# Norm statistics made one stage earlier: sums and root ahead of the last residual, with new interleaving tables

## The chip, the cores and the metric

The kernel runs on one core of a Trainium2 chip. The metric is the device time in microseconds (us) of one execution. Five engines work from instruction streams of their own and meet only at semaphores: TensorE (PE), VectorE (DVE), ScalarE (ACT), GpSimd (POOL) and SyncE (SP), which issues most of the transfers.

## The reference, cut to what matters

Two transformer-like layers over x of shape 4 x 1024 x 256, each with an attention and a feed-forward part, modulated by a condition:

```python
h = _layernorm(x) * (1 + ca) + sa
x = x + ga * attn(h)          # layer 0: mamba2 (a state-space scan), layer 1: deltanet (linear attention)
h = _layernorm(x) * (1 + cb) + sb
x = x + gb * ffn(h)           # down projection, top-2 of 8 experts, shared expert, up projection, core
```

There are four norms, numbered g = 0 (before the mamba attention), 1 (before the first feed-forward part), 2 (before the linear attention) and 3 (before the second feed-forward part). Every norm is over the 256 features of a token: mean, variance, then (x - mean) / sqrt(variance + 1e-5). The change touches when norms 0 and 2 are made, not what they compute.

## The kernel before, in words

**Blocks.** The 1024 positions are cut into NBLK = 8 blocks of 128, with all four batch rows r = 0..3 of a block worked on together. State (the mamba state, the linear attention's state) passes from block to block, so each attention is a chain over blocks.

**Stages and the loop.** `walk` writes the order of work for every engine alike. A pass of its loop (`eng.Fori(1, NBLK - 1)`, six passes, i = 1..6) has two halves. In the first, `attn0(i+1)` (mamba, block i+1) runs beside the feed-forward part of layer 0 for block i and the head of that of layer 1 for block i-1. In the second, `attn1(i)` (linear attention, block i) runs beside the rest of layer 1's feed-forward part and the head of layer 0's for block i+1. Ahead of the loop stand a setup half (`attn0(0)`), a first half (`attn0(1)` beside `ffn(0, 0)`), and a half of `attn1(0)` beside the second setup; behind it `ffn(0, 7)` alone, `attn1(7)` beside `ffn(1, 6)`, and `ffn(1, 7)` alone.

**The interleaving tables.** `beside(attn, ffn, ahead)` takes a list with one count for each step of the attention (a step is what lies between two `yield`s: 23 steps of `attn0`, 32 of `attn1`): so many feed-forward slots are issued, then one attention step. All engines read the same lists, so each engine's stream is a fixed order, and an engine that waits holds up all that stands behind it. The feed-forward part has 56 slots (`FFN_SLOTS`), in this order: `down`; hidden tiles in pairs such as `(2, 3)`; `out` of a unit in four slots, one per batch row; `gates`; `norm_sums`, `norm_root`, `norm_rows` (the norm of the *other* feed-forward part, in three pieces), `turn_next`, `core`, `turn`, `up`. HEAD is the first 17 slots (to the third `out` slot of the shared expert), TAIL the other 39, and a half of the loop issues TAIL and then HEAD. The tables named in the change are AHEAD0 and AHEAD1 (first and second half of a pass), FIRST_AHEAD0, SETUP_AHEAD1 (the halves ahead of the loop) and LAST_AHEAD1 (behind it).

**A norm, on DVE.** `norm_sums` (L1020) waits for x and makes four bn_stats, four bn_aggr and variance + eps; `norm_root` (L1036) makes the reciprocal root in 12 dependent instructions on 128x4 values; `norm_rows` (L1041) applies both to x in four instructions (L1046), one per batch row, and signals each (`xn_made`). PE turns the rows (L1421), ACT scales them to hT (L751). Before the change, `attn0` and `attn1` do all three pieces in their first step. `dve_n[g]` is a chain of 15 counted steps per norm; each step makes DVE wait for its own last instruction.

**The ends of the attentions, on DVE.** The last step of `attn0` is `out_row(3)` (L1129 to L1137: it waits for PE's output product L1496, multiplies and adds into x); the last of `attn1` is the residual (L1053, L1054), which waits for PE's `out2`. Then comes the next half's first slots and norm.

**Other lines that the prediction uses.** In `attn0`, PE's L1475 turns xs and needs the row before finished by DVE (L1153); L1507 reads the state, L1513 adds to it, L1518 makes the diagonal part; DVE's scans are L1110. In the slot `turn` PE (L1714) turns the experts' sum, which needs the last weighing on DVE (L1320 of the last unit, done in slot `core`), and ACT copies it (L906) for `up` (L1721). In `attn1`, `project_v` (L1428 with `lin_w`) needs `lst_made` of the row before (DVE L1238); DVE's `am` products are L1230. The slot `gates` is PE's L1671, which needs the gates (DVE L1302) and the gelu of tile 6 (ACT L890); the shared expert's slots need ACT's copy of the turned gates (L901).

**SP.** `load_x(i + 2)` (L488) is issued once norm 1 of block i+1 has read the old x.

## Time and profile before

| | |
|---|---|
| median of 3 runs | 1825.71 us (1824.18 to 1827.39) |
| profiled execution | 1818.07 us, its span 1816.3 us |
| mean granted TensorE clock | 0.945 of full speed |
| PE busy | 1577.5 us, 87% |
| DVE busy | 1264.1 us, 70% |
| ACT busy | 735.3 us, 40% |
| POOL busy | 250.8 us, 14% |

The span is the time from the first to the last instruction of the profiled execution; 1.8 us of that execution lie outside it. Busy times overlap between engines. A matmul on f32 shows as two instructions, so a slot of one matmul is counted x2. "PEclk" is the granted TensorE clock as a share of 2.4 GHz: 0.5 is 1.2 GHz. In a timeline, square brackets give how long the engine was idle ahead of a row, and who released it.

### The profile page before, as it was taken

The numbers are of one execution on the slowest core, as the hardware profiler recorded it, in microseconds if no ns is written. First come the engines' busy times: TensorE is split into PE (matmuls) and PEld (weight loads), VectorE is DVE, ScalarE is ACT, GpSimd is POOL, SyncE is SP. The second block draws the span as 40 slices with busy tenths as digits, with TensorE's granted clock in tenths as the row PEclk, the third lists the DMA queues.
The fourth block names the chain that finished last, engine by engine and source line by source line (L and its number), as shares of the span: only waits on it lengthen the run. The fifth ranks groups of instructions, "written<-read, shape, count | busy, mean of one in ns | idle before, by whom it ended". The sixth has DMA issues, their size and how long they took to land.

```text
span 1816.3 us, 29437 instructions
## 1 busy us (share of the span) xinstructions
PE 1577.5 (87%) x10204; PEld 1115.3 (61%) x10204; DVE 1264.1 (70%) x3416; ACT 735.3 (40%) x1291; POOL 250.8 (14%) x358
## 2 busy tenths in 40 slices
PE   4776977799998899898998899998998989999968
PEld 3554654567666666556665666656665666665646
DVE  5795884588766986678765987758766887644642
ACT  0315422463444434453442634443443633434432
POOL 2150230013100230013200230003200131000000
PEclk8797987999999999999999999989998999999989
DMA  5131120012110211012110111001201111010010
GB/s 238 33 114 24 56 53 12 1 33 65 36 36 14 56 42 36 24 34 64 36 36 14 38 47 48 24 16 56 62 13 37 32 53 36 24 24 12 1 35 12
DMA packets 70271, 73.83 MB, mean 41 GB/s; under 512 B 4821, under 2 KB 63207, under 8 KB 69354
## 3 DMA queue, kind: packets, MB, share of 16 engines
q1 hardware_dynamic: 66666, 59.28, 10.2%
q0 software_dynamic: 3456, 12.58, 3.7%
q8 instruction: 92, 1.51, 0.3%
q14 instruction: 57, 0.47, 0.1%
HBM read 54.01 MB, written 5.26 MB: 33 GB/s over the span
## 4 chain that ended last, share of the span: by engine, by line
PE 63%; DVE 19%; issue 9%; ACT 6%; POOL 2%; DMA 0%; SPq 0%; DVEq 0%; POOLq 0%; ACTq 0%
PE F L1689 13%; PE F L1665 12%; PE A L1428 11%; PE F L1708 3%; PE A L1593 2%; DVE area_s L1110 2%; PE A L1584 2%; PE A L1604 2%; PE F L1692 2%; PE F L1428 2%; PE A L1496 2%; PE A L1513 1%; DVE area_s L1089 1%; PE F L1721 1%; PE A L1518 1%
## 5 line engine op out<-in xcount | busy, mean ns | idle before, releaser
L1689 PEld LDWEIGHTS F<-ffn_w,u_ring 128*128 128x128 f32 x2688 | 336.2, 194 | 94.0 <-issue 73.0
L1689 PE MATMUL F<-ffn_w,u_ring 128*128 128x128 f32 x2688 | 357.5, 280 | 21.3 <-issue 19.4
L1665 PE MATMUL F<-gl,ffn_w 128*128 128x512 f32 x672 | 335.7, 622 | 10.8 <-ACT u_ring L890 8.9
L890 ACT ACTIVATE u_ring<-F,ffn_c 128x512 f32<-128x512 f32 x336 | 225.1, 688 | 247.5 <-PE F L1665 245.7
L1665 PEld LDWEIGHTS F<-gl,ffn_w 128*128 128x128 f32 x672 | 118.5, 196 | 121.5 <-issue 86.2
L1320 DVE SCALAR_TENSOR_TENSOR fo<-F,gates,fo 128x128 f32<-128x128 f32 x448 | 125.8, 343 | 89.5 <-PE F L1689 86.1
L1428 PE MATMUL A<-hT,w_in 128*128 128x128 f32 (+1 forms) x704 | 159.6, 379 | 0.0
L709 POOL DMA_DIRECT2D x<-x x24 | 21.0, 874 | 838.5 <-DVE x L1054 656.7
L1428 PEld LDWEIGHTS A<-hT,w_in 128*128 128x128 f32 x704 | 103.7, 208 | 40.2 <-issue 40.0
L1428 PE MATMUL A<-lin_w,hT 128*128 128x512 f32 (+1 forms) x256 | 100.2, 521 | 20.3 <-DVE lst L1238 16.3
L1110 DVE TENSOR_TENSOR_SCAN area_s<-area_v,ident 128x256 f32<-128x256 f32 x96 | 94.4, 1042 | 0.0
L1428 PEld LDWEIGHTS A<-lin_w,hT 128*128 128x128 f32 x256 | 45.8, 196 | 56.0 <-issue 29.1
L861 ACT ACTIVATE tz<-A 128x512 f32<-128x512 f32 x32 | 19.1, 597 | 147.4 <-PE A L1604 147.4
L1199 DVE TENSOR_TENSOR xs<-A,rope 128x512 f32<-128x512 f32 x32 | 22.1, 692 | 72.5 <-PE A L1428 71.8
L751 ACT ACTIVATE hT<-A,mod_c 128x128 f32<-128x128 f32 x128 | 46.4, 468 | 61.7 <-PE A L1421 61.7
L1496 PE MATMUL A<-w_out,xs 128*128 128x256 f32 x256 | 63.1, 389 | 0.0
L751 ACT ACTIVATE hT<-F,mod_c 128x128 f32<-128x128 f32 x128 | 46.3, 470 | 41.2 <-PE F L1421 41.2
L1230 DVE TENSOR_TENSOR area_v<-A,upto 128x512 f32<-128x512 f32 x64 | 41.2, 685 | 30.7 <-PE A L1584 30.6
L1089 DVE SCALAR_TENSOR_TENSOR area_s<-area_v,mam_c,area_s 128x512 f32<-128x512 f32 x64 | 48.0, 751 | 18.0 <-ACT area_s L785 16.8
L1708 PE MATMUL F<-ffn_w,gh 128*128 128x256 f32 x256 | 58.6, 382 | 0.3 <-ACT hT L751 0.3
L1475 PE MATMUL A<-ident,xs 128*128 128x128 f32 x128 | 22.8, 307 | 38.0 <-DVE xs L1173 25.5
L818 ACT ACTIVATE ygq<-xs 128x512 f32<-128x512 f32 x32 | 20.2, 632 | 84.0 <-DVE xs L1153 84.0
(247 smaller groups left out, 2811.8 us busy)
## 6 DMA issues: line engine op xcount, KB each, us to landing
area_v<-decays SPq DMA_DIRECT2D x24, 512.0 KB, 3.7
x<-x POOLq DMA_DIRECT2D x24, 512.0 KB, 4.5
x<-gate_bias SPq DMA_DIRECT2D x21, 512.0 KB, 3.8
eb<-decays SPq DMA_DIRECT2D x64, 128.0 KB, 3.0
ffn_w<-in_ffn_w SPq DMA_DIRECT2D x2, 3232.0 KB, 16.3
x<-in_x SPq DMA_DIRECT2D x8, 512.0 KB, 5.1
ygq<-decays SPq DMA_DIRECT2D x8, 512.0 KB, 4.2
out<-x SPq DMA_DIRECT2D x8, 512.0 KB, 2.9
```

Of the source, the lines that this page charges most:

```text
L751: last = act.activation(hT[s][:, k, r * P:(r + 1) * P], bank[k][:, r * P:(r + 1) * P], ACT.Identity, scale=mod_c[g][:, 1, k, r:r + 1], bia ...
L890: act.activation(u[j % RING][:, :], F[j % 2][:, :], ACT.Gelu, bias=ffn_c[y][:, col:col + 1]).then_inc(u_made[y].sem, 1)
L1089: c.step(dve, blk, dve.scalar_tensor_tensor(o, src[:, :, k:k + P], w[k], o, ALU.mult, ALU.add))
L1110: last = dve.tensor_tensor_scan(seg[:, q:q + 2 * P], src[:, q:q + 2 * P], ident2[:, :], 0.0, ALU.mult, ALU.add)
L1230: dve.tensor_tensor(v3(am[k], 4), v3_(A[k][:, :], 4), bc(upto[:, :].unsqueeze(1), P, 4, P), ALU.mult).then_inc(am_made.sem, 1)
L1320: last = dve.scalar_tensor_tensor(fo[:, w], src[:, w], gates[:, r, e:e + 1], fo[:, w], ALU.mult, ALU.add)
L1428: last = pe.matmul(dst, lhs(k), rhs(k), start=(k == 0), stop=(k == KD - 1))
L1496: last = pe.matmul(bank[:, 0:D], yg_of[r][:, m, :], w_out[:, m, :], start=(m == 0), stop=(m == 3))
L1584: last = pe.matmul(A[q][:, n * D:(n + 1) * D], qkT[32 * q:32 * q + 32, 2 + n, :], qpar[32 * q:32 * q + 32, n, :, :], start=True, stop=True)
L1665: pe.matmul(F[j % 2][:, :], w[:, c0:c0 + P], gl[:, :], start=True, stop=True).then_inc(hid_raw[y].sem, 1)
L1689: last = pe.matmul(F[2 + n % 2][:, t], u[j % RING][:, t], w[:, c0:c0 + L], start=(j == js[0]), stop=(j == js[-1] and not shared))
L1708: pe.matmul(o, ghT[:, k, t], w[:, W_CORE + k * D:W_CORE + (k + 1) * D], start=(r % 2 == 0 and k == 0), stop=False, skip_group_check=True)
```

## The change

`norm` is taken apart in the attentions: with `ready` (both halves of the loop), `attn0` and `attn1` begin with `norm_rows` alone. Sums and root of norm 2 are now made at the end of `attn0`, ahead of its `out_row(3)`; those of norm 0 of block blk+2 at the end of every `attn1` but the last, ahead of the residual of its last batch row. In the sixth pass that is a norm of a block 8, which doesn't exist: SP adds 16 to the semaphore of x so that the wait is met, and the result isn't used. The chain of 15 steps is closed in `norm_root`. Five interleaving tables have new counts.

```diff
-                beside(attn0(i + 1), then(ffn(0, i, (3, i - 1), TAIL), ffn(1, i - 1, None, HEAD)), AHEAD0)
-                beside(attn1(i), then(ffn(1, i - 1, (1, i + 1), TAIL), ffn(0, i + 1, None, HEAD)), AHEAD1)
+                beside(attn0(i + 1, True), then(ffn(0, i, (3, i - 1), TAIL), ffn(1, i - 1, None, HEAD)), AHEAD0)
+                beside(attn1(i, True), then(ffn(1, i - 1, (1, i + 1), TAIL), ffn(0, i + 1, None, HEAD)), AHEAD1)
...
             middle(NBLK - 2)
+            sp.wait_ge(x_in.sem, 16 * NBLK)
+            sp.sem_inc(x_in.sem, 16)
             store(NBLK - 3)
...
-            def attn0(blk):
+            def attn0(blk, ready=False):
                 c = dve_a0
-                norm(0, blk)
+                if not ready:
+                    norm_sums(0, blk)
+                    norm_root(0, blk)
+                norm_rows(0, blk)
...
                     else:
+                        if ready:
+                            norm_sums(2, blk - 1)
+                            norm_root(2, blk - 1)
                         out_row(r)
...
-            def attn1(blk):
+            def attn1(blk, ready=False):
                 c = dve_a1
-                norm(2, blk)
+                if not ready:
+                    norm_sums(2, blk)
+                    norm_root(2, blk)
+                norm_rows(2, blk)
...
                     yield
+                    if r == B - 1 and not (isinstance(blk, int) and blk == NBLK - 1):
+                        norm_sums(0, blk + 2)
+                        norm_root(0, blk + 2)
                     dve.wait_ge(*out2_raw(blk, r))
...
-AHEAD0 = [5, 4, 5, 0, 0,
-          5, 1, 0, 6, 1, 6, 2,
-          0, 0, 2, 3, 0, 1, 3,
-          4, 5, 0, 3,
+AHEAD0 = [4, 4, 6, 0, 0,
+          5, 0, 0, 6, 2, 6, 3,
+          0, 0, 2, 2, 0, 1, 5,
+          4, 3, 0, 3,
           ]
-AHEAD1 = [1, 7, 9, 2, 0,
+AHEAD1 = [0, 8, 9, 2, 0,
           4, 3, 3, 0, 2, 0, 0,
-          3, 3, 1, 0, 2, 0, 1,
-          0, 1, 1, 0, 0, 0, 3,
-          0, 5, 5, 0, 0, 0]
-FIRST_AHEAD0 = [2, 0, 7, 4, 4,
-                1, 2, 1, 2, 1, 2, 5,
-                3, 1, 5, 1, 0, 5, 4,
-                3, 1, 1, 1,
+          2, 4, 1, 0, 2, 0, 1,
+          0, 1, 1, 0, 3, 0, 2,
+          1, 4, 3, 0, 0, 0]
+FIRST_AHEAD0 = [0, 1, 2, 3, 11,
+                0, 3, 1, 0, 4, 1, 8,
+                0, 1, 7, 0, 0, 4, 7,
+                0, 1, 1, 1,
                 ]
-LAST_AHEAD1 = [1, 3, 5, 8, 2,
-               4, 1, 0, 1, 7, 1, 1,
-               0, 2, 1, 1, 1, 0, 1,
-               2, 3, 4, 1, 2, 0, 0,
+LAST_AHEAD1 = [2, 2, 7, 4, 3,
+               4, 2, 1, 0, 8, 0, 1,
+               0, 2, 1, 0, 2, 0, 1,
+               2, 3, 4, 0, 3, 0, 0,
                0, 3, 1, 0, 0, 0]
...
-                0, 0, 0, 1, 0, 0, 0,
-                0, 0, 0, 1, 0, 0, 0,
-                1, 4, 1, 4, 2, 2]
+                0, 0, 0, 1, 0, 0, 1,
+                0, 0, 1, 0, 0, 0, 0,
+                0, 5, 1, 3, 2, 2]
```

(The last hunk is SETUP_AHEAD1.)

## Rows read from the trace of the kernel before

**Rows 1.** The page, section 4: the chain that ended last, by engine.

```profile
PE 63%; DVE 19%; issue 9%; ACT 6%; POOL 2%; DMA 0%; SPq 0%; DVEq 0%; POOLq 0%; ACTq 0%
```

**Rows 2.** Busy time of one whole loop pass (start:end; length; engines; PEclk; DMA).

```profile
775.00:983.00 208.00, 188.59 (x1249) 133.23 (x1249) 153.29 (x417) 90.45 (x160) 28.68 (x40) 0.98 0.14 37
```

**Rows 3.** Who PE waited for in that pass (total, times, longest).

```profile
PE F L1689 <- issue: 3.5, 2, 2.7
PE A L1475 <- DVE xs L1173: 2.3, 1, 2.3
```

**Rows 4.** DVE's timeline around the loop's back edge (start, duration, engine, line).

```profile
770.21 0.42 DVE L1247 TENSOR_TENSOR ygq<-A,lden 128x256 f32<-128x256 f32 x1
772.77 0.42 DVE L1053 TENSOR_TENSOR ygq<-A,gate_bc 128x256 f32<-128x256 f32 x1 [2.14 <-PE A L1428]
777.69 1.40 DVE L1028 BATCH_NORM_STATS2 stats<-x 128x6 f32<-128x256 f32 x4
...
782.13 1.38 DVE L1046 TENSOR_SCALAR area_v<-x,mv,rstd 128x256 f32<-128x256 f32 x4
```

**Rows 5.** PE's timeline behind the back edge.

```profile
775.47 0.77 PE L1689 MATMUL F<-ffn_w,u_ring 128*128 128x128 f32 x2 [2.74 <-issue]
...
787.65 1.04 PE L1421 MATMUL A<-ident,area_v 128*128 128x128 f32 x8
```

**Rows 6.** DVE's timeline at the end of attn0.

```profile
880.06 0.72 DVE L1137 TENSOR_TENSOR x<-x,ygq 128x256 f32<-128x256 f32 x1
883.69 0.48 DVE L1135 SCALAR_TENSOR_TENSOR ygq<-A,yst,gate_bc 128x256 f32<-128x256 f32 x1 [2.91 <-PE A L1496]
```

**Rows 7.** PE's timeline in the middle of attn0.

```profile
834.92 0.83 PE L1689 MATMUL F<-ffn_w,u_ring 128*128 128x128 f32 x6
835.59 3.62 PE L1708 MATMUL F<-ffn_w,gh 128*128 128x256 f32 x16
839.05 1.05 PE L1507 MATMUL A<-xs,state 128*128 128x128 f32 x8
...
842.09 1.99 PE L1721 MATMUL F<-ffn_w,gl 128*128 128x256 f32 x8 [0.69 <-ACT gl L906]
```

**Rows 8.** DVE's timeline there.

```profile
829.01 0.68 DVE L1147 TENSOR_TENSOR xs<-A,eb 128x512 f32<-128x512 f32 x1
...
839.15 1.12 DVE L1320 SCALAR_TENSOR_TENSOR fo<-F,gates,fo 128x128 f32<-128x128 f32 x4
...
847.75 0.69 DVE L1152 TENSOR_TENSOR xs<-xs,A 128x512 f32<-128x512 f32 x1 [1.51 <-PE A L1518]
```

**Rows 9.** PE's timeline near the end of attn1.

```profile
960.47 1.13 PE L1428 MATMUL A<-lin_w,hT 128*128 128x256 f32 x4 [1.73 <-DVE lst L1238]
...
961.66 0.83 PE L1689 MATMUL F<-ffn_w,u_ring 128*128 128x128 f32 x6
...
971.70 0.46 PE L1689 MATMUL F<-ffn_w,u_ring 128*128 128x128 f32 x2 [0.77 <-issue]
```

**Rows 10.** Granted clock (column behind POOL) at the back edge and in attn0.

```profile
775.00:776.00 1.00, 0.53 (x2) 0.50 (x2) 0.00 (x0) 0.00 (x0) 0.09 (x1) 0.50 0.43 82
...
781.00:782.00 1.00, 1.00 (x10) 1.00 (x10) 0.83 (x6) 0.47 (x1) 0.00 (x0) 0.88 0.07 16
823.00:825.00 2.00, 2.00 (x11) 2.00 (x10) 2.00 (x5) 1.69 (x6) 0.30 (x1) 0.50 0.00 0
```

**Rows 11.** PE's timeline in attn1(0), ahead of the loop.

```profile
325.57 1.13 PE L1428 MATMUL A<-lin_w,ygq 128*128 128x256 f32 x4 [1.61 <-ACT ygq L870]
...
336.88 1.88 PE L1665 MATMUL F<-gl,ffn_w 128*128 128x512 f32 x4
...
342.44 1.13 PE L1428 MATMUL A<-lin_w,ygq 128*128 128x256 f32 x4 [1.14 <-ACT ygq L870]
```

**Rows 12.** PE's timeline in attn0(1), ahead of the loop.

```profile
172.89 0.60 PE L1671 MATMUL F<-ident,gates 128*9 128x128 f32 x4 [1.78 <-ACT u_ring L890]
175.02 0.77 PE L1689 MATMUL F<-ffn_w,u_ring 128*128 128x128 f32 x2 [1.53 <-issue]
```

More of the change, by code:

```diff
@@ L754, in norm, with attn0 @@
                     last.then_inc(hT_made[g].sem, 1)
-            def attn0(blk):
+            def attn0(blk, ready=False):
                 yield
@@ L824, in attn0, with attn1 @@
                     yield
-            def attn1(blk):
+            def attn1(blk, ready=False):
                 yield
@@ L1040, in norm_root @@
                                                        ALU.mult))
+                chain.close()
             def norm_rows(g, blk):
-                s, chain = g % 2, dve_n[g]
+                s = g % 2
                 xg = v3(x_in_of[g], B)
@@ L1047, in norm_rows @@
                                       rstd[s][:, r:r + 1], ALU.subtract, ALU.mult).then_inc(xn_made[g].sem, 1)
-                chain.close()
             def residual(g, blk, bank, cols, r, n, tmp, chain):
@@ L1054, in residual, with attn0 @@
                 dve.tensor_tensor(x_of[g][:, w], x_of[g][:, w], tmp, ALU.add).then_inc(x_done[g + 1].sem, n)
-            def attn0(blk):
+            def attn0(blk, ready=False):
                 c = dve_a0
-                norm(0, blk)
+                if not ready:
+                    norm_sums(0, blk)
+                    norm_root(0, blk)
+                norm_rows(0, blk)
                 yield
@@ L1174, in silu, with attn1 @@
                                          ALU.add, ALU.mult).then_inc(xs_made.sem, 1)
-            def attn1(blk):
+            def attn1(blk, ready=False):
                 c = dve_a1
-                norm(2, blk)
+                if not ready:
+                    norm_sums(2, blk)
+                    norm_root(2, blk)
+                norm_rows(2, blk)
                 yield
@@ L1429, in over_d, with attn0 @@
                 return last
-            def attn0(blk):
+            def attn0(blk, ready=False):
                 yield
@@ L1530, in attn0, with attn1 @@
                     yield
-            def attn1(blk):
+            def attn1(blk, ready=False):
                 yield
```

## The prediction

> **What bounds the kernel now.** I read the page first: its chain of waits is 63% PE, 19% DVE and 9% issue [rows 1]. So PE's stream, in its fixed order, sets the time, and other engines count where PE waits for them. The busy times by stage then show a regular loop: a pass lasts 208 us with PE busy for 188.59 of them [rows 2]. PE's work isn't changed, so all that six passes can give is their some 19 us each of idle time, and what the clock takes. The table of PE's waits tells whose they are [rows 3]: 3.5 us "issue" (2.7 of it at the back edge [rows 5]), 2.3 for the last xs of the convolution, and smaller ones such as 1.73 for `lst` [rows 9]. None is a wait for the rows of norm 0 or 2. That is the main reading: the moved work is not what PE waits for.
>
> **The moved sums and root.** Their price is the distance from the first bn_stats to the rows: 782.13 - 777.69 = 4.44 us per norm [rows 4]. Ahead of attn1's last residual DVE has been idle for 2.14 us (from the end of L1247 at 770.63) [rows 4]; with 4.44 us put there the residual starts at 770.63 + 4.44 = 775.07 instead of 772.77, 2.3 us late. Ahead of out_row(3) DVE is idle 2.91 us from 880.78 [rows 6]; the residual starts at 885.2 instead of 883.69, 1.5 us late. The rows come earlier: behind attn0 at 885.2 + 0.9 = 886.1 instead of about 889.2, 3.1 us; at the back edge by about as much less whatever DVE's own jump back costs.
>
> Who feels either? PE turns the rows at 787.65 without an idle gap, 12 us behind the back edge [rows 5], since nine of its own slots stand ahead; behind attn0 there are eight, before and after. AHEAD0's new start, 4 and 4 instead of 5 and 4, lets the turning go up by one slot, but 14 slots stand ahead of the next step (the dt product) both times, and 17 in AHEAD1, so PE gets to that step at the same time. Behind the late residuals stand, on DVE, the weighing of the shared expert and the rows; PE's next need of that weighing is the `out` slots of the third unit after it, some 10 us behind the back edge. POOL's accumulate transfer of x and SP's loads behind it wait for the late residual too, and are needed half a stage later or more. I take 0 for the move itself. Bounds: -0.5 us a pass (a little of PE's wait goes) to +0.4 (the weighing behind attn0 comes just in time now). In pass six the unused norm adds 4.44 us on DVE while PE works alone on slots: 0. Without that cover it would cost 2.3 us once. SP's added wait stands behind `middle(6)` and ahead of a store; all eight x have landed by then: 0.
>
> **AHEAD1 (second half).** Old and new counts, added up, agree up to step 11, then differ by one slot of 0.7 us before a row's transposes: 0, since what follows is PE's own work. The difference is at the end: ahead of step 23 (`project_v(3)`) 46 slots instead of 43, ahead of step 27 (the attention product of row 3) 53 instead of 51, ahead of step 28 it is 56 both times. Two waits are there [rows 9]. PE waits 1.73 us for `lst` at 960.47; the three `out` slots now put in front of it are the x6 row, which holds up PE for 0.69 us (961.66 to 962.35): that much is saved. The slot `gates` now has the attention product between it and the shared expert, so that ACT's copy of the gates runs beside it: the 0.77 us "issue" ahead of 971.70 goes. Together 0.69 + 0.77 = 1.46 us. What is late next is DVE: top-two now comes before scale_qk(3) and the gates and first weighing before row 2's residual, but by my count qpar(3) is done within 0.3 us of PE's wanting it. So -1.5 us a pass; bounds 0 (ACT or DVE takes the wait over) and -2.2.
>
> **AHEAD0 (first half).** Up to step 9 the new counts only bring the two slots (16, 17) and (18, 19) behind convolution steps; DVE, which decides the wait of 2.3 us on xs [rows 3], gets the same work in the same order: 0. Then the last `out` slot (0.67 us, 834.92 to 835.59 [rows 7]) goes ahead of the state product of row 0: it delays DVE's L1147, which started at 829.01 with no idle time [rows 8], so the chain behind it is up to 0.67 us late, while PE has 0.67 us less to do later; equal. But the slots `core` and `turn` now both stand ahead of the state product of row 1 (step 14), and only `core` did. `turn` needs DVE's last weighing, which is behind three DVE operations of row 1: it ends at 839.15 + 1.12 = 840.27 [rows 8], plus the 0.67 us = 840.94. PE is through with `core` at 839.05 (the start of L1507 [rows 7]; the slot that left and the late start cancel). New wait: 840.94 - 839.05 = 1.89 us. It saves the 0.69 us wait for ACT's copy ahead of `up` [rows 7], as the state products now lie between. Net +1.2 us. Is it hidden later? The next thing that DVE waits for is PE's L1518 behind the same slots, 1.51 us idle ahead of 847.75 [rows 8], so the delay goes straight on to DVE's scans and from them to PE. Bounds: -0.7 (if the weighing is in time and only the ACT wait goes) and +1.9. The changes in steps 18 to 20 move `out` slots to places where DVE decides: 0.
>
> Sum over six passes: 6 x (-1.5 + 1.2) = -1.8 us.
>
> **Outside the loop.** SETUP_AHEAD1 brings the hidden pair (2, 3) from 336.88 up to the wait of 1.61 us at 325.57 [rows 11], where ACT is at its gelus anyway, and takes them away from in front of the copy that PE awaits for 1.14 us at 342.44. The most that this gives is 1.61 + 1.14 = 2.75 us, the least 0 (the pair then waits for ACT in the other's place); as the pair can't start before the gelus of the pair ahead of it, I take a little under the upper end, -2.3. FIRST_AHEAD0 is redone wholly: the dt step comes behind 3 slots rather than 9, and 11 slots are put between the first two convolution steps. The waits around the gates are 1.78 + 1.53 us [rows 12]; between the gates and their copy PE must still wait. I take -2, bounds -6 and +3. LAST_AHEAD1 moves one or two slots here and there: 0, bounds +-2. Together -4.3.
>
> **The sum.** -1.8 - 4.3 = -6.1 us. On the profiled execution that is 1818.07 - 6.1 = 1812.0. That execution lies 7.6 us (0.4%) under the median of the runs, so against the median: 1825.7 - 6.1 = 1819.6; I forecast 1819.5 us.
>
> **A rule that could turn it.** At the back edge, where PE has been idle for 2.74 us, the granted clock is 0.50 of full speed (1.2 GHz) and stays there until about 781 [rows 5, 10]; behind the 2.3 us wait for xs it is 0.50 from 823 to 825 [rows 10]. So waits of this size cost a second time. The Trainium skill (TensorE: Matmul & The Clock Gate, What's actually happening) says that the clock is granted by how busy PE has been of late and that the idle state is the half rate; by that rule the new 1.89 us wait ahead of `turn` can bring a stretch at 1.2 GHz of its own. The trace agrees at the two places named. What the rule would do to this sum is rival C.
>
> **Rivals.**
> A. *The wait ahead of `turn` isn't there* (DVE's chain is not late, or PE comes later than I count). Then the first half gives -0.5 and not +1.2: 6 x (-1.5 - 0.5) - 4.3 = -16.3, time 1809.5. For it: every number in that wait is a difference of 1 to 2 us between two streams. Against: both streams are read from one pass, and the order is certain.
> B. *Nothing moves*: the waits filled in attn1 reappear at DVE (its idle time is small there), the setup gain and the cost ahead of `turn` cancel: 1825. For it: PE's stream is the bound and its work is unchanged. Against: the 1.73 and 0.77 us waits have slots put right in front of them.
> C. *Slower: the new wait lowers the clock.* The place is the slot `turn`, once a pass. A fall like that at 823 costs about half its 3 us, 1.3 to 1.5 us; one like that at the back edge (from before 775 to 781) half of the 5.6 us that PE works in it, 2.8 us. With 2.8: 6 x (-1.5 + 1.2 + 2.8) - 4.3 = +10.7, time 1836. It decides from (4.3 + 1.8 + 3.7) / 6 = 1.6 us a pass. For it: both falls above [rows 10]. Against: the wait of 1.73 us at 960.47 is followed by products of the usual duration [rows 9].
>
> **Chances.** Forecast (1815 to 1824) 0.42; A (below 1815) 0.2; B (about 1825, within 0.2% of it) 0.23; C and whatever else makes it slower 0.15. The measurement can tell 0.2% (3.65 us) from no change: faster means below 1822.1, slower above 1829.4. Of the forecast's share I put 0.37 below 1822.1, with A that makes 0.57 and a little more from B's lower side, 0.58; same 0.27; slower 0.15. The range runs from 1808, which holds A, to 1830, which leaves C's full price out; the forecast's own range is 1815 to 1824.
>
> **What would show it.** Right if: the waits of PE behind DVE's L1238 in the second half fall from 1.7 to about 1 us and the 0.77 us ahead of the shared expert's slots is gone; a wait of PE's L1714 on DVE `fo` L1320 of 1 to 2 us appears in each pass and the 0.69 us on ACT L906 goes; the 2.74 us at the back edge stays; DVE's residual L1053 stands about 2.3 us later behind L1247, without an idle gap; a pass is 207.4 to 208 us long. Wrong if: PE's L1421 shows waits for `xn` in the loop, if the back edge's idle time changes with DVE's, if the clock falls at a new place, or if passes shorten by 1 us or more.

## The result, and the profile after

The changed kernel takes 1798.94 us (median of 4 runs, 1797.18 to 1802.44); the kernel before, timed beside it, 1825.66. The ratio is 0.9862, 95% interval 0.9849 to 0.9874: 26.7 us faster where 6 were forecast, and under the range. Two kernels of the experiments, m5 and m12, had one execution each in a slow state (2343.6 and 1919.7 us, mean granted clock 0.64 and 0.82), which their medians and ratios below leave out. The changed kernel's lines are numbered a little higher: L1421 is now L1435, L1428 L1442, L1475 L1489, L1665 L1679, L1689 L1703, L1714 L1728, L1721 L1735; DVE's L1238 is L1249, L1320 L1334, L1173 L1181.

The profiled executions are 1818.07 and 1802.44 us. The first is 7.6 under its median, the second 3.5 over its own, so between them only 15.6 us are to be accounted for. Busy time of stretches of the kernel before (start:end; length; PE, PEld, DVE, ACT, POOL; granted clock as a share of 2.4 GHz; DMA share; GB/s), two passes, the part behind the loop up to the last feed-forward part, and the sum over the whole span, which was cut into eight stretches for it:

```profile
983.00:1191.00 208.00, 189.76 (x1249) 133.94 (x1249) 153.21 (x417) 90.43 (x160) 28.65 (x39) 0.97 0.14 37
1191.00:1399.00 208.00, 189.80 (x1249) 133.98 (x1249) 153.21 (x417) 90.44 (x160) 29.32 (x39) 0.97 0.14 37
1603.00:1742.00 139.00, 129.72 (x861) 89.75 (x861) 75.74 (x236) 55.20 (x89) 1.71 (x2) 0.95 0.06 14
...
sum 1816.30, PE 1577.47 PEld 1115.27 DVE 1264.06 ACT 735.30 POOL 250.76; mean PE 197.18 PEld 139.41 DVE 158.01 ACT 91.91 POOL 31.34
```

The same of the changed kernel:

```profile
773.00:978.30 205.30, 186.35 (x1249) 131.03 (x1249) 153.51 (x419) 90.74 (x160) 29.46 (x39) 0.98 0.14 38
978.30:1184.40 206.10, 187.75 (x1249) 132.28 (x1249) 152.53 (x416) 90.74 (x160) 29.47 (x39) 0.98 0.14 38
1591.00:1722.80 131.80, 123.56 (x862) 86.70 (x862) 79.41 (x258) 55.02 (x89) 1.71 (x2) 1.00 0.06 15
...
sum 1800.70, PE 1566.12 PEld 1104.02 DVE 1267.60 ACT 733.87 POOL 251.94; mean PE 195.77 PEld 138.00 DVE 158.45 ACT 91.73 POOL 31.49
```

PE has the same 1249 instructions in a pass, and is busy with them for 186.35 and 187.75 us instead of 188.59 [rows 2], 189.76 and 189.80. Over the span PE is busy for 1577.47 - 1566.12 = 11.35 us less, and idle for (1816.3 - 1577.47) - (1800.7 - 1566.12) = 4.25 us less. The same work in less busy time means the clock. Added up over windows of 1 us, the time at half clock (1.2 GHz) is 198.8 us before and 176.0 after. The difference of 22.8 us, at half speed, is worth 11.4: that is the busy time that went. In five passes of the loop (567 to 1603 before, 568.3 to 1591 after) it is 11.1 us of busy time and 2.2 of idle time.

The profiled execution before was a good one, but the mean granted clock is on record for every execution of the experiments, and 2 x (1 - clock) x span is its time at half clock. On the mean that is 206 us for 69 executions of the kernel before and 170 us for nine of the changed kernel. Half of these 36 us is 18 of the 25.6 us between their mean spans; an estimate, since the clock is recorded with three digits (up to 1.8 us either way in one execution). The other 7.7 us are close to the 6.1 that were forecast for everything but the clock.

The ends of the halves in the two traces (the end of PE's last product of each attention) say where. The setup and attn0(0), whose code is unchanged, took 4.3 us longer in the execution after (to 143.58 for 139.31), which is against the gain. The halves of FIRST_AHEAD0 and SETUP_AHEAD1 give 0.7 and 2.8, the six passes of the loop 13.7 (to 1593.12 for 1606.06) and what lies behind them 2.7.

The page of the changed kernel has no whole chain to set beside [rows 1]: its chain breaks off after 18% of the span.

```profile
PE 14%; DVE 2%; ACT 1%; issue 1%; POOL 0%; DVEq 0%; POOLq 0%; ACTq 0%
```

That of one of the experiments, m4, is whole and as before:

```profile
PE 62%; DVE 20%; issue 8%; ACT 6%; POOL 2%; DMA 0%; SPq 0%; DVEq 0%; POOLq 0%; ACTq 0%
```

DVE's timeline at the back edge of the changed kernel shows the move:

```profile
768.47 0.42 DVE L1258 TENSOR_TENSOR ygq<-A,lden 128x256 f32<-128x256 f32 x1
768.81 1.40 DVE L1030 BATCH_NORM_STATS2 stats<-x 128x6 f32<-128x256 f32 x4
...
773.24 0.42 DVE L1055 TENSOR_TENSOR ygq<-A,gate_bc 128x256 f32<-128x256 f32 x1
...
777.40 1.38 DVE L1049 TENSOR_SCALAR area_v<-x,mv,rstd 128x256 f32<-128x256 f32 x4
```

Between L1258 and the residual L1055 now stand sums and root, without a gap: the residual comes 4.77 us behind L1258 where it came 2.56 behind L1247 [rows 4], 2.2 us late for 2.3 forecast. The rows stand 3.9 us behind PE's start over the back edge (773.49) where they stood 6.7 behind it [rows 4, 5].

Now PE's timeline of a pass of the changed kernel, its idle times in square brackets:

```profile
773.49 0.77 PE L1703 MATMUL F<-ffn_w,u_ring 128*128 128x128 f32 x2 [2.50 <-issue]
811.36 1.98 PE L1679 MATMUL F<-gl,ffn_w 128*128 128x512 f32 x4 [1.37 <-ACT u_ring L892]
814.20 1.12 PE L1679 MATMUL F<-gl,ffn_w 128*128 128x512 f32 x2 [0.86 <-ACT u_ring L892]
819.52 0.66 PE L1489 MATMUL A<-ident,xs 128*128 128x128 f32 x4 [0.53 <-DVE xs L1181]
836.68 0.66 PE L1728 MATMUL F<-ident,fo 128*128 128x128 f32 x4 [1.79 <-DVE fo L1334]
957.20 1.13 PE L1442 MATMUL A<-lin_w,hT 128*128 128x256 f32 x4 [1.06 <-DVE lst L1249]
966.60 0.49 PE L1703 MATMUL F<-ffn_w,u_ring 128*128 128x128 f32 x2
978.76 0.77 PE L1703 MATMUL F<-ffn_w,u_ring 128*128 128x128 f32 x2 [3.02 <-issue]
```

Answering to [rows 9]: the wait for `lst` is 1.06 us instead of 1.73, and the shared expert's first slot (966.60) has no idle time in front of it instead of 0.77. To [rows 7]: `turn` (L1728) has a new wait of 1.79 us, and the one of 0.69 for ACT is gone. To [rows 5]: the 2.5 to 3 us at the back edge stay. One thing was not foreseen: the wait of 2.3 us for the last xs [rows 3] has come apart into 1.37, 0.86 and 0.53, together longer than it was. The idle times are close to what was forecast. What was not is the clock: before, the granted clock behind that wait was 0.50 [rows 10] in five of six passes, at 614, 822, 1030, 1238 and 1446, for 3.4 us each; after, in none.

### The profile page after: what moved, and what is told of

The parts are those of the page before. It is cut to its first block and busy times, and to the rows that moved or that the text cites. A ratio compares the mean times of both kernels' runs of the same rounds, so it can differ in the third digit from the quotient of the medians.

```text
span 1800.7 us, 29549 instructions
## 1 busy us (share of the span) xinstructions
PE 1566.1 (87%) x10204; PEld 1104.0 (61%) x10204; DVE 1267.6 (70%) x3438; ACT 733.9 (41%) x1288; POOL 251.9 (14%) x358
## 5 line engine op out<-in xcount | busy, mean ns | idle before, releaser
L1703 PEld LDWEIGHTS F<-ffn_w,u_ring 128*128 128x128 f32 x2688 | 335.7, 194 | 90.4 <-issue 65.8
L1703 PE MATMUL F<-ffn_w,u_ring 128*128 128x128 f32 x2688 | 357.1, 280 | 17.5 <-issue 15.3
L1679 PE MATMUL F<-gl,ffn_w 128*128 128x512 f32 x672 | 335.1, 621 | 20.1 <-ACT u_ring L892 18.7
L1334 DVE SCALAR_TENSOR_TENSOR fo<-F,gates,fo 128x128 f32<-128x128 f32 x448 | 125.9, 344 | 127.5 <-PE F L1703 123.4
L1679 PEld LDWEIGHTS F<-gl,ffn_w 128*128 128x128 f32 x672 | 118.9, 196 | 133.4 <-issue 84.1
L1442 PE MATMUL A<-hT,w_in 128*128 128x128 f32 (+1 forms) x704 | 154.9, 372 | 0.0
L1442 PEld LDWEIGHTS A<-hT,w_in 128*128 128x128 f32 x704 | 98.9, 199 | 39.1 <-issue 39.0
L1442 PE MATMUL A<-lin_w,hT 128*128 128x512 f32 (+1 forms) x256 | 99.3, 517 | 17.5 <-DVE lst L1249 13.5
L1442 PEld LDWEIGHTS A<-lin_w,hT 128*128 128x128 f32 x256 | 45.2, 194 | 51.1 <-issue 27.3
L1510 PEld LDWEIGHTS A<-w_out,xs 128*128 128x128 f32 x256 | 48.1, 198 | 5.6
```

The lines of the kernel that those rows point to most:

```text
L1334: last = dve.scalar_tensor_tensor(fo[:, w], src[:, w], gates[:, r, e:e + 1], fo[:, w], ALU.mult, ALU.add)
L1442: last = pe.matmul(dst, lhs(k), rhs(k), start=(k == 0), stop=(k == KD - 1))
L1510: last = pe.matmul(bank[:, 0:D], yg_of[r][:, m, :], w_out[:, m, :], start=(m == 0), stop=(m == 3))
L1679: pe.matmul(F[j % 2][:, :], w[:, c0:c0 + P], gl[:, :], start=True, stop=True).then_inc(hid_raw[y].sem, 1)
L1703: last = pe.matmul(F[2 + n % 2][:, t], u[j % RING][:, t], w[:, c0:c0 + L], start=(j == js[0]), stop=(j == js[-1] and not shared))
```

## The experiments

Each kernel is one edit away from one of the two. The ratio is to runs of the kernel before beside it (medians 1824.2 to 1825.7). Passes go from PE's work behind one back edge to that behind the next: the second to the fifth of the loop's six, each in one profiled execution. "Half clock" is the length of the stretches at 1.2 GHz in such a pass, the one at the back edge that it begins with among them.

| kernel | median, us | ratio to before (95%) | four passes, us | half clock in each, us |
|---|---|---|---|---|
| before | 1825.7 | 1 | 207.8 207.8 208.1 208.0 | 10.2 10.2 10.2 13.6 |
| changed | 1798.9 | 0.9849 to 0.9874 | 204.7 205.3 206.1 205.6 | 6.8 6.8 10.2 6.8 |
| m1, move only | 1827.6 | 0.9993 to 1.0025 | 205.8 208.5 208.0 208.4 | 6.8 13.6 13.6 13.6 |
| m2, tables only | 1800.9 | 0.9829 to 0.9891 | 206.7 205.5 205.1 204.9 | 10.2 6.8 6.8 6.8 |
| m3, slot put back | 1797.4 | 0.9810 to 0.9868 | 205.0 204.6 205.0 204.6 | 6.8 6.8 6.8 6.8 |
| m4, turn later | 1799.5 | 0.9801 to 0.9879 | 204.0 204.9 204.4 205.1 | 6.8 6.8 6.8 6.8 |
| m5, AHEAD1 old | 1822.7 | 0.9982 to 1.0014 | 210.2 206.6 210.4 209.4 | 17.0 6.8 17.0 13.6 |
| m12, AHEAD0 old | 1798.7 | 0.9833 to 0.9890 | 204.8 204.8 204.8 204.5 | 6.8 6.8 6.8 6.8 |
| m6, outer tables old | 1804.6 | 0.9876 to 0.9915 | 206.0 205.9 204.9 204.9 | 10.2 6.8 6.8 6.8 |
| m9, fill ahead of xs | 1824.5 | 0.9980 to 1.0021 | 209.7 206.1 210.0 206.3 | 17.0 6.8 17.0 6.8 |
| m9b, fill behind | 1843.7 | 1.0096 to 1.0150 | 211.9 211.5 211.6 211.7 | 17.0 in each |
| m13, less work | 1826.8 | 0.9999 to 1.0029 | 208.7 208.6 208.4 208.4 | 13.6 in each |
| m18, twice less | 1825.5 | 0.9977 to 1.0006 | 207.9 208.0 211.1 210.9 | 10.2 13.6 20.4 20.4 |
| m14, more work | 1809.2 | 0.9883 to 0.9942 | 207.1 205.9 206.9 206.1 | 10.2 6.8 10.2 6.8 |
| m15, AHEAD1 alone | 1806.2 | 0.9867 to 0.9913 | 207.3 204.7 204.6 204.8 | 13.6 6.8 6.8 6.8 |
| m17, step 23 alone | 1805.3 | 0.9880 to 0.9913 | 206.5 204.9 204.6 205.0 | 13.6 6.8 6.8 6.8 |
| m16, one slot in step 26 | 1834.2 | 1.0034 to 1.0068 | 210.0 210.5 209.4 210.4 | 13.6 in each |

### The move against the tables (m1, m2)

The moved sums and root alone, all tables old; and the kernel before with all five new tables.

> The changed kernel with all five interleaving tables of the kernel before: only the move of the sums and the root is left of the change. Theory (the gain is made by the tables, by shorter waits of TensorE and by the clock behind them): within 0.2% of the kernel before, 1822 to 1829 us, the 2.3 us wait for xs and the half-clock stretch behind it still there in every pass. Rival (the move relieves VectorE and carries the gain): near the changed kernel, under 1812 us.

> The kernel before with all five new tables: the sums and the root stay where they were. Theory (tables carry the gain): 1797 to 1806 us, the wait for xs split in three and no half-clock stretch behind it, passes near 205.5 us. Rival (the tables need the move, since the sums would stand in VectorE's queue where the new order wants the residual): over 1812 us, with a longer wait of TensorE at the first gate or the first projection after the back edge.

1827.6 and 1800.9 us. The move is worth nothing by itself, and the tables don't need it. In m1 itself the one pass of the four without a half-clock stretch behind xs, the first, is 2.4 us shorter than the others on the mean.

### One slot put back, and the turn later (m3, m4)

```diff
-          5, 0, 0, 6, 2, 6, 3,      # m3, AHEAD0 steps 5 to 11
+          5, 1, 0, 6, 1, 6, 3,
-          0, 0, 2, 2, 0, 1, 5,      # m4, AHEAD0 steps 12 to 18
+          0, 0, 1, 3, 0, 1, 5,
```

> The changed kernel with two entries of AHEAD0 put back: slot (16,17) again ahead of step 9 and not behind step 6, the other slot shifted with it. Theory (the split of the one long wait for xs keeps TensorE at full clock): the 2.3 us wait and the half-clock stretch of 3.4 us behind it return in every pass, about 1.6 us x 6, so 1806 to 1811 us. Rival (the gain comes from the filled waits in attn1 alone): within 0.2% of the changed kernel, 1796 to 1802 us. The idle sum of TensorE in a pass is the same by both theories.

> The changed kernel with steps 14 and 15 of AHEAD0 changed from 3, 1 to 1, 3: the turn to keys comes behind the state products of one more row. Theory (the new 1.8 us wait for fo ahead of the turn is a real cost of every pass): the wait goes, 0.7 to 1.2 us x 6 less, 1791 to 1795 us. Rival (the wait only moves to the next product, or the 0.69 us wait for ScalarE comes back and the later turn delays the end of the stage): 1797 us or more.

(The expectation of m4 names the old counts wrongly; they are 2, 2 and become 1, 3.) m3 brought the wait ahead of L1489 back, 2.05 us long, and no half clock behind it: 1797.4 us. PE in m3, and busy times and granted clock (the column behind POOL) there:

```profile
817.54 0.66 PE L1489 MATMUL A<-ident,xs 128*128 128x128 f32 x4 [2.05 <-DVE xs L1181]
```

```profile
817.00:821.00 4.00, 3.46 (x31) 3.47 (x32) 3.96 (x10) 3.59 (x11) 1.04 (x1) 1.00 0.00 0
```

So it isn't the splitting of this wait that gained. In m4 the wait at `turn` went (0.69 us for ACT is back), and passes are 0.8 us shorter on the mean, 204.6 against 205.4, but the median is the same; its profiled execution has, behind the loop, one stretch of 6.8 us at half clock more and one longer by 3.4. Of what the wait at `turn` costs, nothing is seen in the whole.

### Which of the two loop tables (m5, m12), and the outer ones (m6)

> The changed kernel with the old AHEAD1, the other four tables new. Theory 1 (the loop's gain is the half-clock stretch behind the wait for xs, which the new AHEAD0 removes; AHEAD1 gives back the waits of 0.67 and 0.77 us at the end of attn1): no stretch in attn0, idle time of TensorE up by 1.4 us a pass, so 1805 to 1811 us. Rival (AHEAD1 is what removes the stretch): the 3.4 us at half clock comes back in every pass, 1815 to 1822 us.

> The changed kernel with the old AHEAD0, the other four tables new. Theory 1 (the new AHEAD0 removes the stretch at half clock behind the wait for xs): the stretch comes back, 1.7 us a pass, and the wait ahead of the turn of 1.8 us goes for one of 0.69, -1.1 us a pass: 1799 to 1806 us. Rival (AHEAD1 or the phase of the pass removes it): no stretch, only the shorter waits, 1790 to 1795 us.

> The changed kernel with the old FIRST_AHEAD0, SETUP_AHEAD1 and LAST_AHEAD1, the two loop tables new. From the offsets of the two traces: setup gave 2 us, LAST 4 us, the stretch after the loop 3 us: 1804 to 1810 us. Rival (these were effects of the clock that the new loop has anyway): 1797 to 1802 us.

With the old AHEAD1 everything is lost (1822.7 us), with the old AHEAD0 nothing (1798.7). m5 has none of the stretches behind xs and lies where the kernel before lies all the same, since it has others. Granted clock (the column behind POOL) of m5 ahead of and at its back edge:

```profile
761.00:768.00 7.00, 6.85 (x60) 5.27 (x59) 0.93 (x3) 0.60 (x1) 0.00 (x0) 0.51 0.01 2
768.00:771.00 3.00, 1.57 (x6) 0.88 (x6) 2.79 (x15) 0.38 (x1) 0.00 (x0) 1.00 0.02 5
771.00:778.00 7.00, 4.62 (x8) 2.51 (x9) 3.75 (x16) 0.69 (x1) 0.86 (x1) 0.53 0.31 60
```

The stretch from 761 begins 2 us behind the 0.77 us wait ahead of the shared expert's slots (ended at 759.15). m12 has the 2.05 us wait for xs and full clock behind it, in every pass but the last (from 1433 its clock is 0.50 again). The outer tables are worth 1804.57 - 1798.94 = 5.6 us by the medians. The expectation put 4 us of this on LAST_AHEAD1, and m6 doesn't bear that out: with the old LAST_AHEAD1 its clock behind the loop is 1.00 as well, over as long a stretch.

```profile
1591.00:1723.00 132.00, 123.24 (x861) 86.69 (x861) 79.00 (x256) 55.20 (x89) 1.71 (x2) 1.00 0.06 13
```

The two halves ahead of the loop take 223.6 us in m6 and 220.8 in the changed kernel, 2.8 of the 5.6 us. Where the other 2.8 come from can't be read from the two profiled executions, which are 0.3 us apart (1802.8 and 1802.4 us).

### Work put into the wait, and behind it (m9, m9b)

One projection of 1.8 us, made for nothing, ahead of the wait for xs (m9), or behind the turn of row 0 (m9b), both in the kernel before.

```diff
+                over_d(A[1][:, :], lambda k: w_in[:, k, DI:DI + P], lambda k: h[:, k, :])
                 pe.wait_ge(*xs_made(blk, XM - 1))
```

> The kernel before with one redundant projection (1.8 us of products, written where the next ones overwrite it) ahead of the wait for xs in all eight attn0: more work, put where TensorE stands idle for 2.3 us. Theory (an idle time of 2.3 us is what brings the half clock behind it): the wait shrinks to about 0.5 us, the stretch goes, 1812 to 1819 us in spite of the added work. Rival (the stretch has another cause, or the work is not hidden): 1824 us or more.

> The kernel before with the same redundant projection behind the turn of xs of row 0, where TensorE has no idle time. If work in the idle time is what counts in the fill ahead of the wait, this one is slower: 8 x 1.8 = 14 us on the path, and with the half clock still there 1836 to 1845 us. If what decides is where in time the wait falls and not its length (the wait of 2.05 us with the changed kernel's slot put back had no half clock behind it), the longer pass moves the wait and the stretch is missing in some of the passes: 1828 to 1836 us, passes of unequal length.

PE's turn of xs in m9, and then the busy times and clock of a stretch ahead of its back edge:

```profile
827.62 0.66 PE L1476 MATMUL A<-ident,xs 128*128 128x128 f32 x4 [0.59 <-DVE xs L1173]
```

```profile
768.00:775.00 7.00, 7.00 (x61) 5.50 (x61) 0.00 (x0) 0.60 (x1) 0.00 (x0) 0.56 0.01 2
```

The wait fell from 2.32 to 0.59 us and the half clock behind it went, as expected; the time did not move, since 6.8 us at half clock came in every second pass at the end of attn1, where m5 has them. Neither expectation foresaw a stretch there: one was traded for another. m9b is 19.5 us slower than the kernel before for 8 x 1.8 = 14 us of work, with its stretch behind xs in every pass and a new one of 3.4 us some 25 us ahead of the back edge.

### Is it the length of a pass? (m13, m14, m18)

```diff
                         for j in js:
+                            if y == 1 and n == 3 and (j == js[1] or (j == js[2] and r == 0)):
+                                continue
```

This is m13; m18 leaves out twice as many, and m14 repeats five such products in the changed kernel.

> The kernel before, all tables old, with five of the sixteen products of one expert (unit 3, in the second FFN of each pair) left out: 1.4 us less of TensorE's work a pass, at the start of attn1, 70 us from the wait for xs and 80 us from the end of attn1. Theory P (the pass length decides where in time the idle times fall, and with that whether half clock follows): the 3.4 us stretch behind the wait for xs goes in most passes though that wait stays at 2.1 to 2.3 us, passes of 205 to 206 us, 1800 to 1808 us in all, twice and more the work taken out. Rival W (it is the filled waits at attn1's end themselves): the stretch stays, and only the work goes, 8 x 1.4 = 11 us: 1812 to 1816 us.

> The changed kernel, all tables new, with five redundant products of the same expert (overwritten by the next ones): 1.4 us more a pass at the same place. Theory P: half-clock time rises above the 6.8 us a pass, passes of 207 to 210 us, 1814 to 1825 us. Rival W: only the work is added, 11 us: 1808 to 1812 us, with 6.8 us a pass at half clock as in the changed kernel.

> The kernel before, tables old, with ten products of the second FFN of each pair left out, 2.8 us of TensorE's work a pass at the start of attn1. With five left out (1.4 us) the pass kept its 208.0 us and half-clock time took the difference. If the pass length holds at 208.0 and then gives way all at once: passes of 204.8 to 205 us, 1798 to 1806 us. If half-clock time takes this up too: 1823 us or more. If it was chance in that one kernel: work alone, 22 us, 1803 us with passes of 205.2 and the same 10 to 13.6 us at half clock.

Busy times of one pass of m13 and of one of m18:

```profile
993.00:1201.00 208.00, 188.81 (x1239) 132.91 (x1239) 152.78 (x417) 90.44 (x160) 29.33 (x39) 0.97 0.14 37
```

```profile
989.00:1200.00 211.00, 189.82 (x1229) 133.93 (x1229) 153.24 (x417) 90.33 (x160) 29.75 (x40) 0.95 0.14 37
```

Ten instructions less in a pass, or twenty, and PE is busy for about as long as with all 1249. But these edits took next to nothing off PE's path. The 1.4 and 2.8 us of the expectations are too much: in PE's stream 32 instructions take 3.73 us and the 22 that are left take 2.62, so 1.1 us went in m13, and at that rate 2.2 in m18. And the products left out had been covering a wait: right behind them PE now waits for DVE to add the shared expert's bank to `fo` (L1313), in every pass. The kernel before, m13, and the wait in m18:

```profile
886.04 3.73 PE L1689 MATMUL F<-ffn_w,u_ring 128*128 128x128 f32 x32
892.18 1.04 PE L1421 MATMUL A<-ident,area_v 128*128 128x128 f32 x8
```

```profile
896.62 2.62 PE L1691 MATMUL F<-ffn_w,u_ring 128*128 128x128 f32 x22
901.93 0.93 PE L1691 MATMUL F<-ffn_w,u_ring 128*128 128x128 f32 x6 [0.97 <-DVE fo L1313]
902.70 1.04 PE L1421 MATMUL A<-ident,area_v 128*128 128x128 f32 x8
```

```profile
897.51 0.71 PE L1691 MATMUL F<-ffn_w,u_ring 128*128 128x128 f32 x4 [1.64 <-DVE fo L1313]
```

From the first of these rows to the turn of the rows (L1421) PE takes 6.14 us in the kernel before and 6.08 in m13: of 1.1 us left out, 0.06 was gained. In m18 the wait takes 1.64 of 2.2 us. The medians, 2.0 and 0.1 us above that of the kernel before beside them, therefore don't show that removed work is given back by the clock, though the mean time at half clock, by the clocks on record, is 217 and 220 us here against 205 beside them. Both theories named for m13 fell as forecasts, and neither was tested: the pass stayed at 208 us because next to nothing had left PE's path, and what the length of a pass does by itself stays open. In the changed kernel, five more products at the same place, some 9 us in all, cost 10.2, about as plain counting says.

### Which part of AHEAD1 (m15, m16, m17)

In the kernel before, AHEAD1's steps 22 to 28 only; m15 has the whole new table.

```diff
-# steps 22 to 28 of AHEAD1: 0, 0, 0, 3, 0, 5, 5
+                            0, 3, 0, 2, 0, 5, 3     (m17)
+                            0, 0, 0, 3, 1, 4, 5     (m16)
```

> The kernel before with the new AHEAD1 and nothing else. Theory A (AHEAD1 alone carries the loop's gain): passes of about 205 us and 6.8 us of half clock in each, 1802 to 1809 us (the changed kernel with the outer tables old: 1804.6). Rival (it needs the new AHEAD0 or the outer tables beside it): over 1815 us.

> The kernel before with one FFN slot of AHEAD1 moved from step 27 to step 26, into the wait for lst: that wait falls from 1.73 to about 1.06 us, the one of 0.77 us for the last gate stays. Idle time alone: 0.7 us a pass, 4 us, 1820 us. If the density of work around the end of attn1 must pass a point before the clock gives anything back, this edit alone gives nothing: passes still 208 us, 1823 to 1828 us. If this wait is the one that matters: passes of 205 us, under 1810 us.

> The kernel before with three FFN slots of AHEAD1 brought forward to step 23, one from step 25 and two from step 28: the 0.77 us wait at the last gate goes, the wait for lst stays at 1.73 us. Idle time alone: 0.8 us a pass, 5 us, 1820 us. If this place is the one that matters (in the kernel with only the old AHEAD1 a stretch at half clock began 2 us behind this wait in some passes): passes of 205 us, under 1810 us. If both waits must go: 1823 to 1828 us.

Both expectations of m16 and m17 had their places wrong. Step 23's three slots stand ahead of the wait for `lst`, so that m17 fills both waits; m16's slot fills neither. PE in m17, then in m16:

```profile
822.42 0.66 PE L1475 MATMUL A<-ident,xs 128*128 128x128 f32 x4 [2.31 <-DVE xs L1173]
959.68 0.70 PE L1428 MATMUL A<-lin_w,hT 128*128 128x256 f32 x2 [1.06 <-DVE lst L1238]
969.11 0.49 PE L1689 MATMUL F<-ffn_w,u_ring 128*128 128x128 f32 x2
```

```profile
969.87 1.13 PE L1428 MATMUL A<-lin_w,hT 128*128 128x256 f32 x4 [1.73 <-DVE lst L1238]
977.88 1.15 PE L1584 MATMUL A<-xs 32*128 32x256 f32 x16 [1.05 <-issue]
982.23 0.46 PE L1689 MATMUL F<-ffn_w,u_ring 128*128 128x128 f32 x2 [0.77 <-issue]
```

m17 is the changed kernel's end of attn1, but for one slot that stands ahead of step 27 and not 26, with nothing else changed: 1805.3 us, as the whole AHEAD1 gives (1806.2). Three slots brought forward a few steps are 20 of the 26.7 us. m16 put a new wait of 1.05 us at the same place and lost 8.8 us (interval of its ratio 1.0034 to 1.0068): passes are 210.1 us on the mean, 2.1 longer, of which 1.3 us are idle time (the rest is busy time, against a profiled execution of the kernel before with less half clock than most). m17 shortened its two waits by 1.44 us in each of six passes, 8.7 us, and gained 20.1; m16 opened 6.3 and lost 8.8. The clocks on record tell the two apart. The time at half clock, on the mean, is 205 us for the kernel before beside them, 182 for m17 and 206 for m16. So 11.5 of m17's 20.1 us are the clock's, and of m16's 8.8 next to none: the filled waits were worth 2.3 times their length, more than half of it by the clock, and the opened one cost 1.4 times its length, which the clock doesn't explain.

m17 also settles what is not the reason. Its wait for xs ends at 822.42 and was 2.31 us; that of the kernel before ended at 822.24 and was 2.32:

```profile
822.24 1.12 PE L1475 MATMUL A<-ident,xs 128*128 128x128 f32 x4 [2.32 <-DVE xs L1173]
```

Granted clock of m17, then of the kernel before, behind them:

```profile
821.00:824.00 3.00, 1.58 (x14) 1.59 (x15) 2.91 (x8) 2.99 (x9) 1.04 (x1) 1.00 0.00 0
824.00:827.00 3.00, 3.00 (x29) 3.00 (x28) 2.97 (x7) 1.46 (x5) 0.34 (x1) 1.00 0.02 6
```

```profile
822.00:825.00 3.00, 2.76 (x13) 2.76 (x14) 3.00 (x9) 2.69 (x9) 1.04 (x1) 0.53 0.00 0
```

PE's products around the two are the same ones in the same order. One kernel goes on at 2.4 GHz, the other at 1.2. The same shows inside one execution: in the kernel before, the first pass's wait of 2.31 us is followed by full clock, those of the five later passes (2.31 to 2.33 us) by half.

```profile
407.36 0.66 PE L1475 MATMUL A<-ident,xs 128*128 128x128 f32 x4 [2.31 <-DVE xs L1173]
```

```profile
407.00:410.00 3.00, 2.64 (x24) 2.64 (x25) 3.00 (x8) 2.81 (x9) 1.04 (x1) 1.00 0.00 0
```

The wait's length alone does not decide. What the expectation of m9b named, that it matters where in time a wait falls, stays a rival: these times count from the first instruction of an execution, and no run moved a wait in time and nothing else.

### A further step (m11, m19, m20)

The head of the next FFN made one slot longer, that slot put into the 1.06 us wait for `lst`, and the turn later as in m4: m11, and again with more rounds m20, beside the changed kernel itself (m19).

```diff
-ALL, HEAD, TAIL = range(len(FFN_SLOTS)), range(17), range(17, len(FFN_SLOTS))
+ALL, HEAD, TAIL = range(len(FFN_SLOTS)), range(18), range(18, len(FFN_SLOTS))
```

> The changed kernel with two further steps: the head of the next FFN that runs in attn1 has 18 slots and not 17, the last one in the wait of 1.06 us at attn1's end (0.8 us a pass moved out of attn0), and the turn to keys behind the state products of one more row (idle time of TensorE 1.0 us a pass less in that run alone). Theory: 1.8 us of idle time a pass less, 1786 to 1792 us. Rival P (the pass length meets the clock differently, as putting the turn later alone, with 1.0 us less idle time, left the median at the changed kernel's): 1796 to 1802 us or more.

> The changed kernel itself, in more rounds, beside the variant with both further steps: 1797 to 1802 us.

> The changed kernel with the head of 18 slots and the later turn, in more rounds: if its 1795 us against 1799 was a real difference, 1792 to 1796 us, with an interval of its ratio below that of the changed kernel; if it was chance, 1797 to 1801 us. The profile shows whether passes are shorter than 204.8 us, the shortest seen so far in steady passes.

m11: 1794.7 us, ratio 0.9811 to 0.9881. m20: 1795.4 us (1786.66 to 1806.01), ratio 0.9805 to 0.9861; m19: 1798.2 us, 0.9836 to 0.9875. Some 3 us, twice with the same sign, but the intervals overlap, so that it isn't shown to be faster. Its runs lie 19 us apart. In m20's profiled execution PE is busy for 188.58 and 188.76 us in two of the four passes, with a stretch of 3.4 us at half clock in the middle (at 868, 1278): what the filled wait gave, the clock took in part.

## Why the prediction was wrong

- **The move itself: 0.** Right; m1 shows no difference, m2 that it isn't needed. PE's L1435 never waits for the rows, as said.
- **AHEAD1: -1.5 us a pass.** The waits were right: 0.67 and 0.77 us gone, in every pass, for 0.69 and 0.77 forecast. The price was the step that failed. m15 and m17 give 19.2 and 20.1 us for it, where 6 x 1.44 = 8.7 us of these waits went. The remainder is half-clock time: 6.8 us a pass instead of 10.2 to 13.6, and by the clocks of all executions 186 and 182 us in the whole instead of 205, worth 9.7 and 11.5. The prediction had the two half-clock places in its rows [rows 10] and took them for fixed; it let the clock enter only as rival C, as a price of the new wait, never as a gain of the filled ones.
- **AHEAD0: +1.2 us a pass.** The wait at `turn` is there, 1.79 us for 1.89 forecast, and the 0.69 us is gone. Its price was put too high: against the old table it can't be seen in the median (1798.9 against 1798.7 with the old one, intervals overlapping), and PE's idle time in a pass is 18.5 us against 18.2. Rival A (no wait at `turn`) and rival C (this wait lowers the clock) both fell: behind it PE's products have their usual duration (836.68, 0.66 us). That the time came out below rival A's 1809.5 is none of A's doing.
- **AHEAD0, steps 6 and 9: 0.** Wrong in what happens (the wait for xs came apart into three), right in the price: m3 against the changed kernel is -1.6 us, within what can be told.
- **The loop's idle time: -0.3 us a pass.** (92.2 - 90.0) / 5 = 0.44 us went. Right in the sum, partly by luck, since AHEAD1 saved less of it than its 1.44 us and AHEAD0 cost less than 1.2: in m17, with the old AHEAD0, PE's idle time in a pass is 18.2 us on the mean, 0.7 under the kernel before. PE's busy time fell by 2.2 us a pass, which was taken at 0.
- **Outside the loop: -4.3 us.** m6 gives 5.6. In parts, by the ends of the halves: SETUP_AHEAD1 -2.8 (forecast -2.3), FIRST_AHEAD0 -0.7 (-2). One pair of executions doesn't settle these: FIRST_AHEAD0's half takes 117.1 us here, but 120.3 in m6 with the same old table. LAST_AHEAD1 was taken at 0. Behind the loop PE's clock is 1.00 over 1591 to 1722.8 where it was 0.95 over 1603 to 1742: two stretches of 6.8 us at half clock (from 1603 and 1665) are gone, and the stretch is 7.2 us shorter; the last FFN gives 3.6 us of it back (77.9 us for 74.3), at half clock in its turn. Since m6 has the old LAST_AHEAD1 and neither stretch, that isn't this table's gain; the 0 may well be right.
- **The sum.** The profiled execution was to be 1812.0 us and was 1802.4. The 9.6 us between them are less than the 11.35 of PE's busy time. That the medians stand further apart than the two profiled executions lies in the kernel before: its profiled run was 7.6 us under its median. One of m1, which in time is no different from it, took 1831.7 us (4.1 over its median) with 223.9 us at half clock, 25.1 us more than the one that was read, at half speed 12.5 of the 13.6 us between them. The execution read was a good one in just the quantity that mattered.

## What stays open

Shown: three slots moved at the end of attn1 carry 20 us, and the half-clock time of most passes goes from 10.2 to 13.6 us down to 6.8 with them, whether the wait for xs is split (changed kernel) or not (m3, m12, m17). Not shown: why filling idle time there works on a stretch some 60 us later, which they don't touch. m9 and m5 show the stretches replacing each other; m13 and m18 don't bear on it, since the work they left out came back as a wait for DVE. The Trainium skill (TensorE: Matmul & The Clock Gate, What's actually happening) has the clock granted by how busy PE has been of late. By that rule a denser end of attn1 should keep the clock, and the trace agrees in part: granted clock 0.51 from 761 in m5, full clock up to the idle time at the back edge in the changed kernel; but the kernel before has the same unfilled waits as m5 and no stretch there. And by that sentence alone the two waits for xs of 2.31 and 2.32 us should have been followed by the same clock, and they weren't: it doesn't settle this case, and what else goes into it these runs don't tell.

## What to carry to other kernels

Look up the granted clock behind every wait of the engine that bounds the kernel before pricing a change, and count the total time at half clock as an account of its own beside busy and idle time; a filled wait can be worth about twice its length. When removed work is worth nothing, look for a wait that it had covered before you blame the clock: in m13 0.97 of 1.1 us came back so. Where executions of one order differ by 10 us, read the half-clock time of more than one profile before you take it for fixed. And when tables are changed together, split them first: here one step of one table of five gave 20 of the 26.7 us, and the moved code none.

## What the runs showed of the hardware

- One filler of 1.8 us in each of eight waits of 2.3 us took 3.4 us at half clock away behind the wait and left the time where it was (1824.5 against 1824.2 us), with 6.8 us at half clock in every second pass at another place.
- The same wait, 2.31 and 2.32 us, ended at the same time into the run and with the same products behind it, was followed by the full clock in one kernel and by 3.4 us of half clock in the other; in the kernel before it was followed by the full clock in the first of six passes and by half clock in the others.
- In four kernels with the filled waits (m3, m12, and m15 and m17 but for the first pass in the table) every pass of the table is 204.5 to 205.0 us long, with one stretch of 6.8 us at half clock. With the old order (before, m13, m18) none is under 207.8; m1, with the same old tables, has one of 205.8, also with 6.8 us at half clock.
